# Layer-0 attention: the value products of a unit in two groups of two

### What does this kernel compute?

```python
scores = jnp.einsum('bqhd,bkhd->bhqk', q, k) / jnp.sqrt(jnp.float32(HD))
causal = jnp.tril(jnp.ones((s, s), dtype=bool))
scores = jnp.where(causal[None, None], scores, jnp.float32(-1000000000.0))
probs = jax.nn.softmax(scores, axis=-1)
out = jnp.einsum('bhqk,bkhd->bqhd', probs, v).reshape(b, s, HID)
return out @ w_o
```

### What was edited?

```diff
-    MAX_AT, PV_AT = 1, 2
+    MAX_AT = 1
+    PV_AT = ((), (), (0, 1), (), (2, 3), ())
...
                     turned_score(u, c)
                     if c == MAX_AT and u + 1 < NU:
                         turn_max(u + 1)
-                    if u and c >= PV_AT:
-                        values(u - 1, c - PV_AT)
+                    if u:
+                        for k in PV_AT[c]:
+                            values(u - 1, k)
                     if u + 2 < NU:
                         for i in S_AT[c]:
                             score(u + 2, i)
```

### Where does the old version spend its time?

How to read it: one execution, slowest core, us unless ns; L and a number is a source line. 1 busy time by engine, 2 the same in 40 slices (tenths; PEclk the granted TensorE clock), 3 DMA queues, 4 the chain that set the end, 5 groups by cost and what they waited for, 6 DMA issues and landing times.

```text
span 2906.9 us, 50196 instructions
## 1 busy us (share of the span) xinstructions
PE 2525.4 (87%) x17636; PEld 1887.2 (65%) x17636; DVE 2001.6 (69%) x6442; ACT 1576.8 (54%) x2853; POOL 802.9 (28%) x891
## 2 busy tenths in 40 slices
PE   4988499999999543449999999999999999999998
PEld 2444143343343243337888888999999999999997
DVE  3222477777777338968888987776767676767675
ACT  1444277777777412225656556555555555555553
POOL 3666345521211156411111111111111111111111
PEclk9899699999999876669999999999999999999999
DMA  2444455543333264341121131101110102010100
GB/s 83 136 138 142 139 165 190 187 151 118 110 106 92 59 225 152 129 155 36 39 70 52 43 117 34 39 23 39 66 39 23 39 23 83 23 39 23 39 12 10
DMA packets 137540, 246.16 MB, mean 85 GB/s; under 512 B 23504, under 2 KB 96720, under 8 KB 132176
## 3 DMA queue, kind: packets, MB, share of 16 engines
q1 hardware_dynamic: 123344, 215.18, 22.7%
q0 software_dynamic: 13952, 27.82, 3.1%
HBM read 158.42 MB, written 84.49 MB: 84 GB/s over the span
## 4 chain that ended last, share of the span: by engine, by line
PE 45%; DVE 7%; ACT 2%; issue 2%; DMA 0%; SPq 0%; POOL 0%; DVEq 0%; POOLq 0%
PE ps L1441 10%; PE ps L1534 7%; PE ps L1517 6%; PE ps L1505 6%; PE ps L1427 5%; PE ps L1494 4%; PE ps L1476 2%; PE ps L1463 2%; PE ps L1524 2%; PE ps L1485 2%; DVE m_delta L1769 1%; DVE m_mem L1778 1%; ACT m_eq L1617 0%; DVE m_sk L1724 0%; DVE m_rowmax L1733 0%
## 5 line engine op out<-in xcount | busy, mean ns | idle before, releaser
L786 DVE CUSTOM_DVE_ANT_0 a_masked<-ps,a_behind 128x128 bf16<-128x128 f32 (+3 forms) x1024 | 446.6, 487 | 139.3 <-PE ps L672 137.6
L1441 PE MATMUL ps<-m_xT,m_wqk 128*128 128x512 f32 x1536 | 421.6, 410 | 12.6 <-DVE m_own L1943 10.9
L758 ACT ACTIVATE a_p<-ps 128x1024 f32<-128x1024 f32 (+2 forms) x384 | 338.2, 882 | 149.3 <-PE ps L697 147.6
L1393 POOL TENSOR_TENSOR m_pr<-m_near,m_prec 128x512 f32<-128x512 f32 x128 | 133.6, 1044 | 805.8 <-DVE m_prec L1743 805.8
L1645 ACT ACTIVATE m_am<-ps,m_rd 64x128 f32<-64x128 f32 x896 | 263.1, 356 | 91.1 <-DVE m_rd L1764 88.5
L1441 PEld LDWEIGHTS ps<-m_xT,m_wqk 128*128 128x128 f32 x1536 | 271.4, 190 | 59.6 <-DVE m_own L1943 11.2
L672 PE MATMUL ps<-a_k,a_q 96*128 96x128 bf16 (+3 forms) x1024 | 232.7, 309 | 85.3 <-DVE a_rowmax L786 46.7
L1517 PEld LDWEIGHTS ps<-m_delta,m_kn 128*128 128x128 f32 x1792 | 236.1, 191 | 41.0 <-DVE m_delta L1769 12.6
L1517 PE MATMUL ps<-m_delta,m_kn 128*128 128x129 f32 x1792 | 241.8, 277 | 16.8 <-ACT m_am L1645 12.9
L1778 DVE TENSOR_TENSOR m_mem<-m_mem,ps 128x258 f32<-128x258 f32 x448 | 184.0, 422 | 97.2 <-PE ps L1517 91.3
L1505 PE MATMUL ps<-m_mem,m_sg 128*128 128x129 f32 x1792 | 239.8, 276 | 12.6 <-DVE m_mem L1778 12.4
(11 more groups left out here) (248 smaller groups left out, 4684.7 us busy)
## 6 DMA issues: line engine op xcount, KB each, us to landing
m_xT<-xt_dram SPq DMA_DIRECT2D x32, 1024.0 KB, 5.3
parts<-p_part SPq DMA_DIRECT2D x192, 128.0 KB
a_q<-parts SPq DMA_DIRECT2D x64, 192.0 KB
a_k<-parts SPq DMA_DIRECT2D x64, 192.0 KB
values<-p_v SPq DMA_DIRECT2D x16, 544.0 KB, 4.7
a_v<-values SPq DMA_DIRECT2D x64, 136.0 KB
outs<-a_o POOLq DMA_DIRECT2D x256, 34.0 KB
a_q<-parts SPq DMA_DIRECT2D x64, 128.0 KB
```

What stands on the lines that cost most here:

```text
L758: nc.scalar.activation(pt[u % 2][:, h0:h0 + n, START[k]:START[k + 1]], src, ACT.Exp, scale=float(HD) ** -0.5).then_inc(exp_done, 1)
L786: last = nc.vector.tensor_tensor_reduce(masked[:, to:to + wide], ps[:, 4 + at % 2, h * wide:(h + 1) * wide], behind[:, S - wide:S], 1.0, - ...
L1441: last = nc.tensor.matmul(ps[:, bank, :], weights, x, start=(c == 0 and n == 0), stop=(c == KC - 1 and n == 2))
```

### How fast was the old version?

| What | Value |
| --- | --- |
| median of three runs | 2912.8 us |
| the profiled execution, its own time | 2908.67 us |
| its span in the trace | 2906.9 us |
| 400 to 550 us, inside this stage: PE busy, of 150 us | 138.84 us |
| the same stretch: VectorE busy | 115.34 us |
| the same stretch: ScalarE busy | 115.67 us |
| the same stretch: granted TensorE clock | 1.00 |
| whole span: PE busy, VectorE busy, ScalarE busy | 87%, 69%, 54% |

### Faster or slower?

Run time went up by 0.94%.

The changed kernel takes 2941.03 us (median of four runs, 2936.97 to 2942.0), against 2912.83 us before: a ratio of 1.0094, 95% interval 1.0077 to 1.0112, so it is slower by 28.2 us.

What follows compares the result with a forecast made beforehand. It took a loop through TensorE and VectorE, neither full, as the bound; 0.41 us for block 3 plus 0.49 us of new wait made 0.90 us a unit over 62 units, 56 us or 2969 us; predicted 2965 us, range 2942 to 2980.

Steps and rivals of the forecast that it cites:

- The bounding loop: TensorE and VectorE alternate within a unit: TensorE runs 5.05 us without waiting from score 3 to score 8, then VectorE without gap.
- The new wait at scores 6 and 7: Without block 1 between scores 5 and 6, score 7 would come before its bank is free: about 0.49 us a unit.
- Block 3 costs 0.41 us ahead of score 8: Block 3 moves from behind score 8, under VectorE's stretch, into the stretch TensorE alone sets: +0.41 us a unit.
- Block 1 goes at no gain: Block 1 (0.84 us) leaves the gap between scores 5 and 6; the sum counted only a new wait of about 0.49 us.
- way to the other side: Two fewer changes between 32-bit value and 16-bit products, about 0.3 us each, save 0.6 us a unit: 2901 us; faster 0.05.
- Nothing is given back in VectorE's stretch: From score 8 to the next score 3, VectorE works without a gap; TensorE's idle time at score 3 grows by its loss.
- ScalarE has slack: ScalarE's third exponential waits behind the copy of the maxima in either order, and no chunk of TensorE waits for it.

### Why was the prediction wrong in size and right in direction?

The main cause of the 28.2 us: with value block 1 gone from between scores 5 and 6, TensorE comes to scores 6 and 7 before VectorE has emptied their two banks, and waits 0.54 us in every unit, in the stretch from score 3 to score 8, where nothing takes the lost time up again. Over 63 units that is 34 us; the rest of the change gives 7 us back (0.21 us for block 3, less 0.22 us for a group of value blocks fewer in that stretch, less 0.10 us that VectorE gains behind it: -0.11 us a unit). The proof is the pair of kernels in which VectorE reads 128 instead of 384 columns of scores 4 and 5: in the changed order the time fell from 2941.03 to 2903.22 us, in the order before it stayed at 2911.28 us against 2913.42 us. Without the wait the changed order is thus 8 us faster than the old one.

- **The bounding loop: right.** The forecast said that the unit is a TensorE stretch (score 3 to 8, 5.05 us) followed by a VectorE stretch, and that work moved between them changes its price. All five arrangements of the four value blocks that were run fit this. That TensorE's busy share fell from 138.84 to 133.94 of 150 us shows it too: it waited more, it did not work more.
- **The new wait at scores 6 and 7: right.** Forecast 0.49 us, measured 0.54 us. That the size is so near is in part luck: the forecast took block 1's busy time, 0.84 us, as what its leaving takes away, and by starts this is 0.77 us and the 0.09 us ahead of a group, 0.86 us in all. With blocks 0 and 1 joined alone, the kernel took 2929.24 us against 2913.42 us, more than half of the loss. TensorE starts its matmuls in the order of its program, so the two score chunks held up everything behind them. The Trainium skill, "TensorE: Matmul & The Clock Gate", section "The mechanism", states that matmuls start and end in strict order; no matmul in these traces passes a waiting one.
- **Block 3 costs 0.41 us ahead of score 8: wrong by 0.20 us.** The forecast took the busy time of the block's eight products as its price. Joined to block 2, it held TensorE for 0.21 us (0.78 us for the pair, 0.56 us for block 2 alone). The busy time of a row contains the overlap with the next product and what every group costs once.
- **Block 1 goes at no gain: wrong by 0.22 us, the largest miss.** The forecast counted only the gap that block 1 leaves between scores 5 and 6, and put the gain of standing beside block 0 at nothing in its sum. Joining it to block 0 also ends one group in TensorE's stretch, and a group costs 0.22 us: all four blocks in one group instead of two made that stretch 5.36 us instead of 5.58, and the kernel 13 us slower than before instead of 28. The forecast had this effect only as its way to the other side, a cost at each change between value products and 16-bit products; it is real, but smaller. It assumed 0.3 us for each change between the two kinds of product and counted two changes fewer, 0.6 us. Measured are 0.22 us for a group, which is a change on either side of it; of the four changes that the new order saves, the two of block 1 lie in TensorE's stretch and the two of block 3 lay in VectorE's. In the new order the 0.22 us just cancel block 3's 0.21 us.
- **Nothing is given back in VectorE's stretch: wrong by 0.10 us.** The forecast had VectorE work without a gap from score 8 on, and TensorE's idle time grow at score 3 by all that block 3 leaves behind. Idle time ahead of score 3 did not grow (0.30 us before, 0.29 us after). In the old order block 3 held up score 10, which VectorE was ready for; in the trace after the change TensorE stands ready before score 10 and starts it at 510.94, just behind VectorE's last row of score 8 (510.80 + 0.08 = 510.88), 1.18 us behind score 8 instead of 1.32. VectorE's row for score 10 started 0.71 us behind that for score 9 before and 0.61 us after. With blocks 2 and 3 joined alone the gain is there, 4.79 us for VectorE's stretch instead of 4.89, and the kernel takes 2918.0 us.

- **ScalarE has slack: right.** TensorE's idle time ahead of the turned score products, for which it may have to wait for ScalarE, was 1.0 us in the whole execution before and 1.4 us after.

The sum forecast was 0.41 + 0.49 = 0.90 us a unit. The sum measured is 0.21 - 0.22 + 0.54 - 0.10 = 0.43 us, and 0.43 x 63 = 27 us of the 28.2 us. The range was too narrow on the low side: the forecast named a shorter wait and closer blocks as possible, but took only 4 us off its sum of 2969 us for them, where block 3, the group and VectorE's gain together were worth 0.52 us a unit, some 33 us.

### What carries over to other kernels?

Work of the bounding engine that stands between two chunks of a two-bank hand-over is also the time in which the other engine empties a bank: before moving it, see when the bank comes free, and where the engine would then stand. Price moved work by the distance between starts of its neighbours with and without it, not by its busy time, and count what a group costs once apart from what it costs per column. When two engines alternate, ask of each moved piece in which engine's stretch it stood and in which it will stand.

### What did the runs show of the hardware?

- A group of column-tiled 32-bit value products (17 columns of weights in each of four column groups) between 16-bit products over the whole array costs TensorE 0.22 us beside its columns, with one, two or four blocks in it: 0.09 us ahead of it, and 0.13 us once between its start and the start of the product behind it. Which of the differences causes it, the width of the type or the tiling, no run here separates. The Trainium skill, "TensorEngine Tiling (Array Packing)", section "Key Properties", states that changing the tiling mode drains TensorE; a fixed cost of 0.22 us a group would fit that, but no run here tells a drain from another cause. The columns cost 0.214 us for each 128, for all four column groups together.
- A wait can hide in a busy time. In a unit of the trace after the change, of the new wait of 0.54 us at scores 6 and 7, TensorE's idle time shows only about 0.19 us: 0.05 us ahead of score 6 (507.47 to 507.52) and 0.14 us ahead of score 7 (a product of 384 columns has 0.34 us, so score 6 ends at 507.86, and score 7 starts at 508.00). The rest lies under the modelled ends of the products in front. TensorE's idle time ahead of all scores grew by more, from 0.74 to 1.10 us a unit, but 0.14 us of that stand ahead of score 10 (510.80 to 510.94), in VectorE's stretch, where they cost nothing. Starts show all of the wait, and where it stands.
- Idle time by itself told little: VectorE's idle time ahead of score 6 rose from 0.60 to 1.14 us in the kernel before with shorter reads, and the time did not change.
